# Who computes the low part of the plain weight blocks: VectorE instead of GpSimd, in a split-precision MLP kernel on one core

## The chip, the cores and the metric

The kernel runs on one core of one Trainium2 chip. The metric is the time of one execution in device microseconds; lower is better. Engines go by the names of the profile: PE (TensorE), DVE (VectorE), ACT (ScalarE), POOL (GpSimd), SP (SyncE, which here only starts transfers).

## What is computed

The input x is 2 sequences of 1024 tokens with 256 features. First each sequence gets a residual linear layer picked by an id; then an MLP layer with three branches: one expert picked by a second id and two shared ones, mixed by a gate. Cut to what matters:

```python
x = x + einsum('bsd,bdh->bsh', x, W[cat_ids]) + b[cat_ids][:, None, :]

s0 = relu(x @ swi[0]) @ swo[0]          # 256 -> 1024 -> 256
s1 = relu(x @ swi[1]) @ swo[1]
h  = relu(einsum('bsd,bdf->bsf', x, wi[type_label]))
eo = einsum('bsf,bfd->bsd', h, wo[type_label])
gate_in = concatenate([eo[:, 0], s0[:, 0], s1[:, 0]], axis=-1)
w  = softmax(relu(gate_in @ g1) @ g2)[:, :, None, None]
x  = x + eo * w[:, 0] + s0 * w[:, 1] + s1 * w[:, 2]
```

## The kernel before

**Precision.** Each fp32 operand of a matmul is split in two: a high part (a cast to the fp32r type) and a low part (the operand less its high part). A product is three matmuls: high x high, high x low, low x high (`three`, L747). A matmul has 128 rows and columns of weights and 512 tokens that move.

**Tiling.** The MLP runs as 24 groups j = 0 to 23: six passes (a branch and a pair of 512-token tiles) of four groups, each with 256 of the 1024 hidden features. The first two groups (`direct`) compute the hidden features plainly. From j = 2 on (`DIRECT`) a group uses a Strassen-like scheme: seven products (`product(j, n)`, L863, n = 1 to 7) of weight blocks or sums of them with token parts or sums of them. Products 1, 6, 7, 4 add up in the PSUM bank `chain`, and after 1, 6 and 7 ACT copies the bank to SBUF (`keep(j, 0..2)`, L391, tile `kept`). DVE adds such a copy to three other products (`add_kept`, L533): product 2 (bank `left`, add 0), product 5 (from bank `right` to bank `corner`, add 2), and `right` again after product 3 (add 1). The four hidden tiles are then `left`, `chain`, `corner` and `right`. ACT writes each one's high part with ReLU (`hidden_hi`, L398, tile `h_hi`) and DVE its low part (`hidden_lo`, L527, `h_lo`).

**PE's order** (L946 to L959) is fixed: in group j it runs product 1, product 2, output 0 of group j - 1, product 6, product 5, output 1, product 7, outputs 2 and 3, product 4, product 3, outputs 4 to 7. An output is again three matmuls. That makes 15 products of three matmuls for each group. Product 6 waits for keep(j, 0), product 4 for keep(j, 2), and product 3 for add 2, which has to read `right` before product 3 adds to it (L882, L896, L900).

**Weights.** SP loads group j's block (128 x 1024) into `staged[j % 2]` (L203); it waits (L262) until the block of group j - 2 has been split entirely. The columns 0 to 895 (`PLAIN`) are the output weights and three blocks of the first matrix, used as they are; four sums of blocks, s1 to s4, are made by POOL behind column 1024 (L304 to L309; the second needs none, the third needs the first, and the fourth the third). ACT casts the 896 plain columns (`split_hi`, L367, the cast at L372) and the 512 columns of the sums (`split_hi_sums`, L374, L376) into `m_hi[j % 3]`. POOL computes the low parts `m_lo`: the plain 896 columns at L311, the sums at L313. In the profile nearly all POOL subtractions have the helper's line L290, and DVE's two-tensor subtractions L516.

**ACT's order** in group j (L461 to L507) is keep 0, the plain cast of group j + 1, keep 1, `hidden_hi` of `left`, the cast of the sums of j + 1, keep 2, `hidden_hi` of `corner`, `chain` and `right`. The plain cast waits until the outputs of group j - 2 are done (L370; slots of `m_hi`), which PE finishes just ahead of product 1 of group j. **DVE's order** (L682 to L732) is add 0, `hidden_lo` of `left`, add 2, `hidden_lo` of `corner`, add 1, `hidden_lo` of `chain` and `right`. **POOL's order** (L348 to L355) is, for each group, the four sums, the plain low part, the low part of the sums.

Some groups carry more. POOL makes the four token sums `t_raw` of the next pair behind groups 3, 5 and 9 of its own order (`pair_sums`) and their low parts `t_lo` behind 4, 7 and 11 (`split_sums`). DVE splits token parts at the end of group 2 (`part_lo`, three instructions), and works on the gate in groups 5, 9, 13, 17 (`gate_partial`), 18 and 19; at the end of groups 19 to 22 it adds two finished 128 x 1024 tiles into the result (`add_tile`, L607). In group 20 and 21 it has accumulated banks to add as well (`add_acc`). ACT copies four small tiles for the gate at the end of group 18 (L502).

Of the kernel before, what the change touches and what calls it, by code (L numbers as in the profile page):

```python
# [6 lines left out]
F32 = mybir.dt.float32  # L7
# [39 lines left out]
def build(nc, x_t, cat_w, cat_b, mlp_w, ids, g1, g2, out_t):  # L47
# [7 lines left out]
    with ExitStack() as ctx:  # L55
# [89 lines left out]
        row1_hi_ready = sem("row1_hi_ready")  # L145
        row1_split = sem("row1_split")
        m_split = sem("m_split")
        direct_done = sem("direct_done")
        chain_done = sem("chain_done")
        left_done = sem("left_done")  # L150
# [64 lines left out]
            return DIRECT + j + 1 if j < DIRECT else 2 * j + 2  # L215


        def before(j, each):
            return (j - DIRECT) * each

# [13 lines left out]
        @block.sync  # L234
        def _(sp):
            def load_layer0(b):
                cat = sp.value_load(ids[0:1, b:b + 1])
                for d in range(DC):
                    sp.dma_start(w_raw[:, b, d * D:(d + 1) * D], cat_w[bass.ds(cat, 1), :, d].rearrange("a p n -> p (a n)")
                                 ).then_inc(w_loaded[b][d], 16)  # L240
                if b == 0:
                    first = sp.value_load(ids[0:1, B:B + 1], min_val=0, max_val=EXPERTS - 1)
                    load_wi(sp, bass.ds(first, 1), 0)
                sp.dma_start(bias[:, b, :], cat_b[bass.ds(cat, 1)].rearrange("a p d -> p (a d)")).then_inc(bias_loaded[b], 16)
                return first if b == 0 else None

            first = load_layer0(0)
            for q, (kind, _) in enumerate(PASSES):
                if q == 0:
                    bank = bass.ds(first, 1)  # L250
                elif kind == 0:
                    mlp = sp.value_load(ids[0:1, B + q:B + q + 1], min_val=0, max_val=EXPERTS - 1)
                    bank = bass.ds(mlp, 1)
                else:
                    bank = slice(EXPERTS + kind - 1, EXPERTS + kind)
                for j in range(q * GROUPS, (q + 1) * GROUPS):
                    if j == 0:

                        sp.wait_ge(x_loaded[0][1][DC - 1], 16)
                    if j >= 2:  # L260

                        sp.wait_ge(m_split, second_part(j - 2))  # L262
                    load_group(sp, bank, j)
                    if j == 1:
                        for t in range(HALVES):
                            for d in range(DC):
                                load_x(sp, 1, t, d)
                        load_layer0(1)
                if q == 0:

                    sp.wait_ge(layer0_done, B * HALVES * DC)
                    sp.dma_start(g1_sb[:], g1).then_inc(g_loaded, 16)
                    for d in range(DC):
                        sp.dma_start(g2_sb[:, d, :, :], g2[:, d, :].rearrange("(a c) k -> c a k", c=SQ)).then_inc(g_loaded, 16)

            for b in range(B):
                sp.wait_ge(added[b][0], 3)
                sp.dma_start(out_t[b, :, :, 0:TOK], x1[:, b, 0, :, :]).then_inc(out_written, 16)
            for n, (b, t) in enumerate(PAIRS[PASSES[-1][1]]):
                for d in range(DC):  # L280
                    sp.wait_ge(last_added, n * DC + d + 2)
                    columns = slice(0, TOK // 2 if n * DC + d == 2 * DC - 1 else TOK)
                    sp.dma_start(out_t[b, :, d, t * TOK:(t + 1) * TOK][:, columns], x1_part(b, t, d)[:, columns]
                                 ).then_inc(out_written, 16)
            sp.wait_ge(out_written, 16 * (B + 2 * DC + 1))

        @block.gpsimd
        def _(pool):
# [9 lines left out]
            def split_group(j):  # L298
                raw = staged[:, j % 2, :]
                pool.wait_ge(staged_loaded[j % 2], 16 * (j // 2 + 1))  # L300
                a11, a12, a22, a21 = (raw[:, at:at + P] for at in (A11, A12, A22, RAW_A21))
                s1, s2, s3, s4 = (raw[:, RAW_S + i * P:RAW_S + (i + 1) * P] for i in range(4))
                n = before(j, 4)
                nc.gpsimd.tensor_tensor(s1, a21, a22, ALU.add).then_inc(sums_ready, 1)  # L304
                subtract(s3, a11, a21).then_inc(sums_ready, 1)
                pool.wait_ge(sums_ready, n + 1)
                subtract(s2, s1, a11).then_inc(sums_ready, 1)
                pool.wait_ge(sums_ready, n + 3)
                subtract(s4, a12, s2).then_inc(sums_ready, 1)  # L309
                pool.wait_ge(m_hi_ready, first_part(j))  # L310
                subtract(m_lo[:, j % SLOTS, 0:PLAIN], raw[:, 0:PLAIN], m_hi[:, j % SLOTS, 0:PLAIN].bitcast(F32)).then_inc(m_split, 1)  # L311
                pool.wait_ge(m_hi_ready, second_part(j))
                subtract(m_lo[:, j % SLOTS, S1:SPLIT], raw[:, RAW_S:RAW], m_hi[:, j % SLOTS, S1:SPLIT].bitcast(F32)).then_inc(m_split, 1)  # L313

# [43 lines left out]
        def _(act):  # L358
# [100 lines left out]
            split_hi_sums(DIRECT)  # L459

            for j in range(DIRECT, N):  # L461
                keep(j, 0)
                if j + 1 < N:
                    split_hi(j + 1)
                keep(j, 1)
                hidden_hi(j, 0)
                if j + 1 < N:
                    split_hi_sums(j + 1)
                keep(j, 2)
                if j == KEPT * GROUPS + 3:  # L470

                    act.wait_ge(gate_steps, 7 + B)
                    for i in range(P // SQ):
                        nc.scalar.copy(logits[i * SQ:(i + 1) * SQ, :, :].rearrange("p b k -> p (b k)"), logit_cols[:, 0:B * 3]
                                       ).then_inc(logits_ready, 1)
                if j == 3:
                    t_hi_of(1, 0)
                hidden_hi(j, 2)
                if j == 3:
                    t_hi_of(1, 1)  # L480
                hidden_hi(j, 1)
                hidden_hi(j, 3)
                q = j // GROUPS - 1
                if j % GROUPS == 0 and 0 <= q < KEPT:
                    for d in range(DC):
                        act.wait_ge(outputs_done, acc_done(q, 0, d))
                        nc.scalar.copy(y_part(q, 0, d), acc[0][d][:]).then_inc(y_first, 1)
                if j == 2:
                    for n in range(3, 6):
                        part_hi_of(n)  # L490
                if j == 3:
                    for n in (2, 3):
                        t_hi_of(1, n)
                for pair, first in ((2, 5), (3, 9)):
                    if j in (first, first + 1):
                        for n in range((j - first) * 2, (j - first) * 2 + 2):
                            t_hi_of(pair, n)
                if j == KEPT * GROUPS + 2:

                    act.wait_ge(gate_steps, 2)  # L500
                    for i in range(P // SQ):
                        nc.scalar.copy(gate_all[:, i, :], gate_quarter[i * SQ:(i + 1) * SQ, :]).then_inc(gate_gathered, 1)  # L502
                if j == KEPT * GROUPS + 3:
                    act.wait_ge(neg_max_ready, 1)
                    for b in range(B):
                        nc.scalar.activation(exps[:, b, :], logits[:, b, :], ACT.Exp, bias=neg_max[:, b:b + 1],
                                             accum_out=exp_sum[:, b:b + 1]).then_inc(exps_ready, 1)  # L507
# [6 lines left out]
        def _(dve):  # L514
# [12 lines left out]
            def hidden_lo(j, i):  # L527
                dve.wait_ge(h_hi_ready, 4 * j + nth(j, i))
                nc.vector.scalar_tensor_tensor(out=h_lo[:, j % 2, i, :], in0=hidden[i][:], scalar=0.0,  # L529
                                               in1=h_hi[:, j % 2, i, :].bitcast(F32), op0=ALU.max, op1=ALU.subtract  # L530
                                               ).then_inc(h_split, 1)

            def add_kept(out, product, n):  # L533
                nc.vector.tensor_tensor(out[:], product[:], kept[:, n, :], ALU.add).then_inc(hidden_ready, 1)  # L534
# [146 lines left out]

            for j in range(DIRECT, N):  # L682
                q = (j - 1) // GROUPS - 1
                dve.wait_ge(left_done, before(j, 1) + 1)
                dve.wait_ge(kept_ready, before(j, 3) + 1)
                add_kept(left, left, 0)
# [59 lines left out]
        def _(pe):  # L746
# [116 lines left out]
            def product(j, n):  # L863
# [3 lines left out]
                new_pair = j % GROUPS == 0 or j == DIRECT  # L867
                slot = j % SLOTS
                if n == 1:
                    pe.wait_ge(m_split, first_part(j))  # L870

                    pe.wait_ge(h_split, 4 * (j - 1) + nth(j - 1, 1))
                    if new_pair:
# [4 lines left out]
                if n == 6:  # L878
                    if new_pair:
                        pe.wait_ge(t_split, 4 * pair + 2)  # L880
                    pe.wait_ge(m_split, second_part(j))
                    pe.wait_ge(kept_ready, before(j, 3) + 1)  # L882
                    three(chain, m_hi, S2, slot, *t_sum(pair, 1), False, True).then_inc(chain_done, 1)
                if n == 5:
# [123 lines left out]
```

## Time and profile before

| | |
|---|---|
| median of 3 runs | 268.27 us (268.06 to 268.44) |
| the profiled execution, its own time | 268.48 us |
| its span, first to last instruction | 266.6 us |
| granted TensorE clock, mean | 1.0 |
| busy share PE / DVE / ACT / POOL | 98% / 61% / 56% / 61% |
| PE's share of the chain that ended last | 97% |

The span is the part of the profiled execution that the instructions cover; what lies around it is 268.48 - 266.6 = 1.9 us. A line of a timeline gives start, duration, engine, line of the kernel, operation, output and inputs, shapes and count; a bracket at its end tells how long the engine was idle before it and what ended that. Several equal instructions in a row are merged (x3), and the duration is then that of all of them. PEld is PE loading weights, which goes on beside the matmul before it.

### The profile page before, as it was taken

The numbers are of one execution on the slowest core, as the hardware profiler recorded it, in microseconds if no ns is written. First come the engines' busy times: TensorE is split into PE (matmuls) and PEld (weight loads), VectorE is DVE, ScalarE is ACT, GpSimd is POOL, SyncE is SP. The second block draws the span as 40 slices with busy tenths as digits, with TensorE's granted clock in tenths as the row PEclk, the third lists the DMA queues.
The fourth block names the chain that finished last, engine by engine and source line by source line (L and its number), as shares of the span: only waits on it lengthen the run. The fifth ranks groups of instructions, "written<-read, shape, count | busy, mean of one in ns | idle before, by whom it ended". The sixth has DMA issues, their size and how long they took to land.

```text
span 266.6 us, 3455 instructions
## 1 busy us (share of the span) xinstructions
PE 262.1 (98%) x1158; PEld 217.1 (81%) x1158; DVE 163.4 (61%) x246; ACT 149.9 (56%) x267; POOL 162.2 (61%) x171
## 2 busy tenths in 40 slices
PE   7999999999999999999999999999999999999995
PEld 7788888888888888888888888888888888888884
DVE  3779968635645435654445565345476577985664
ACT  3596457766576555665655744646545755645320
POOL 0269999999958949838944725625626528535000
DMA  5744322012022012102022012022022022000404
GB/s 167 216 168 157 121 79 80 14 69 80 1 81 79 18 61 79 68 16 79 0 79 81 26 53 81 9 71 80 2 79 79 0 79 76 6 0 0 157 4 157
DMA packets 7473, 18.31 MB, mean 69 GB/s; under 512 B 1312, under 2 KB 2080, under 8 KB 7456
## 3 DMA queue, kind: packets, MB, share of 16 engines
q1 hardware_dynamic: 6736, 16.92, 19.2%
q10 hardware_dynamic: 720, 1.18, 1.4%
q8 instruction: 9, 0.15, 0.2%
q14 instruction: 8, 0.07, 0.1%
HBM read 16.00 MB, written 2.10 MB: 68 GB/s over the span
## 4 chain that ended last, share of the span: by engine, by line
PE 97%; DMA 1%; DVE 1%; issue 0%; DVEq 0%
PE acc L750 48%; PE chain L750 23%; PE right L750 12%; PE left L750 6%; PE acc L759 4%; DMA x<-x_t 1%; PE left L805 1%; PE chain L805 1%; PE corner L750 1%; PE corner L805 1%; PE right L805 1%; DVE x_hi L640 0%; DVE x_lo L516 0%; DVE x L741 0%; DVEq L740 0%
## 5 line engine op out<-in xcount | busy, mean ns | idle before, releaser
L290 POOL TENSOR_TENSOR m_lo<-staged,m_hi 128x512 fp32r<-128x512 f32 (+2 forms) x49 | 82.9, 1704 | 76.5 <-ACT m_hi L372 62.5
L750 PE MATMUL acc<-h_lo,m_hi 128*128 128x512 f32 x190 | 73.9, 389 | 0.0
L750 PE MATMUL acc<-h_hi,m_lo 128*128 128x512 f32 x190 | 73.9, 389 | 0.0
L750 PE MATMUL acc<-h_hi,m_hi 128*128 128x512 f32 x190 | 73.9, 389 | 0.0
L396 ACT COPY kept<-chain 128x512 f32<-128x512 f32 x66 | 38.8, 587 | 52.7 <-PE chain L750 52.7
L750 PEld LDWEIGHTS acc<-h_hi,m_hi 128*128 128x128 f32 x190 | 35.7, 188 | 7.5
L750 PEld LDWEIGHTS acc<-h_lo,m_hi 128*128 128x128 f32 x190 | 35.7, 188 | 7.4
L750 PEld LDWEIGHTS acc<-h_hi,m_lo 128*128 128x128 f32 x190 | 35.7, 188 | 7.4
L529 DVE SCALAR_TENSOR_TENSOR h_lo<-left,h_hi 128x512 fp32r<-128x512 f32 x24 | 16.6, 691 | 28.2 <-ACT h_hi L408 28.2
L290 POOL TENSOR_TENSOR staged<-staged 128x128 f32<-128x128 f32 x66 | 31.0, 485 | 1.7
L534 DVE TENSOR_TENSOR left<-left,kept 128x512 f32<-128x512 f32 x22 | 15.3, 695 | 23.3 <-PE left L750 23.3
L529 DVE SCALAR_TENSOR_TENSOR h_lo<-corner,h_hi 128x512 fp32r<-128x512 f32 x24 | 16.6, 690 | 16.3 <-ACT h_hi L408 16.3
L534 DVE TENSOR_TENSOR corner<-right,kept 128x512 f32<-128x512 f32 x22 | 15.4, 698 | 18.2 <-ACT kept L396 18.2
L750 PE MATMUL chain<-t_hi,m_lo 128*128 128x512 f32 x66 | 25.7, 389 | 0.0
L750 PE MATMUL chain<-t_hi,m_hi 128*128 128x512 f32 x66 | 25.7, 389 | 0.0
L750 PE MATMUL chain<-t_lo,m_hi 128*128 128x512 f32 x66 | 25.7, 389 | 0.0
L408 ACT ACTIVATE h_hi<-right 128x512 fp32r<-128x512 f32 x24 | 14.4, 599 | 18.7 <-DVE right L534 18.3
L408 ACT ACTIVATE h_hi<-corner 128x512 fp32r<-128x512 f32 x24 | 14.4, 601 | 18.4 <-DVE corner L534 18.3
L372 ACT CAST m_hi<-staged 128x896 fp32r<-128x896 f32 x22 | 20.8, 944 | 0.0
L529 DVE SCALAR_TENSOR_TENSOR h_lo<-right,h_hi 128x512 fp32r<-128x512 f32 x24 | 16.6, 690 | 3.1 <-ACT h_hi L408 0.3
L290 POOL TENSOR_TENSOR t_lo<-t_raw,t_hi 128x512 fp32r<-128x512 f32 x12 | 15.3, 1294 | 2.5 <-ACT t_hi L415 2.5
L529 DVE SCALAR_TENSOR_TENSOR h_lo<-chain,h_hi 128x512 fp32r<-128x512 f32 x24 | 16.3, 680 | 0.3 <-ACT h_hi L408 0.3
(151 smaller groups left out, 439.8 us busy)
## 6 DMA issues: line engine op xcount, KB each, us to landing
staged<-mlp_w SPq DMA_DIRECT2D x22, 512.0 KB, 3.3
x<-x_t ACTq DMA_DIRECT2D x4, 256.0 KB, 3.6
staged<-mlp_w SPq DMA_DIRECT2D x4, 256.0 KB, 3.2
x<-x_t SPq DMA_DIRECT2D x4, 256.0 KB, 5.0
out_t<-x SPq DMA_DIRECT2D x2, 512.0 KB, 4.8
g_sb<-g SPq DMA_DIRECT2D x1, 768.0 KB, 3.8
out_t<-x SPq DMA_DIRECT2D x3, 256.0 KB, 2.3
w_raw<-cat_w SPq DMA_DIRECT2D x4, 128.0 KB, 2.4
```

The lines of the kernel that those rows point to most:

```text
L290: return nc.gpsimd.tensor_tensor(out, a, b, ALU.subtract)
L372: nc.scalar.copy(m_hi[:, j % SLOTS, 0:PLAIN], staged[:, j % 2, 0:PLAIN]).then_inc(m_hi_ready, 1)
L396: nc.scalar.copy(kept[:, n, :], chain[:]).then_inc(kept_ready, 1)
L408: nc.scalar.activation(h_hi[:, j % 2, i, :], hidden[i][:], ACT.Relu).then_inc(h_hi_ready, 1)
L529: nc.vector.scalar_tensor_tensor(out=h_lo[:, j % 2, i, :], in0=hidden[i][:], scalar=0.0, in1=h_hi[:, j % 2, i, :].bitcast(F32), op0=ALU.ma ...
L534: nc.vector.tensor_tensor(out[:], product[:], kept[:, n, :], ALU.add).then_inc(hidden_ready, 1)
L750: last = nc.tensor.matmul(out[:, columns], half[:, slot, at:at + P], moving[:, columns], start=(start and n == 0), stop=(stop and n == 2), ...
L759: return nc.tensor.matmul(acc[t][d][:], w[:, b, at:at + P], x_part(x, b, t, i), start=start, stop=stop)
L805: return nc.tensor.matmul(hidden[i][:], w[:, 0, at:at + P], moving, start=start, stop=stop, skip_group_check=True)
```

## The change

For all groups from j = 3 on, the low part of the plain 896 columns is computed by DVE (`plain_lo`) and not by POOL. DVE does it for group j + 1 as its first instruction of group j, ahead of add 0. In ACT's order the plain cast of j + 1 moves ahead of keep 0. A new semaphore, `plain_split`, counts these low parts; the count of `m_split` changes with it, and SP's loads and PE's product 1 wait for it. Group 2's plain low part stays on POOL.

```diff
--- before.py
+++ after.py
@@ -145,6 +145,7 @@
         row1_hi_ready = sem("row1_hi_ready")
         row1_split = sem("row1_split")
         m_split = sem("m_split")
+        plain_split = sem("plain_split")
         direct_done = sem("direct_done")
         chain_done = sem("chain_done")
         left_done = sem("left_done")
@@ -215,6 +216,10 @@
             return DIRECT + j + 1 if j < DIRECT else 2 * j + 2
 
 
+        def split_count(j):
+            return second_part(j) if j <= DIRECT else second_part(DIRECT) + j - DIRECT
+
+
         def before(j, each):
             return (j - DIRECT) * each
 
@@ -259,7 +264,9 @@
                         sp.wait_ge(x_loaded[0][1][DC - 1], 16)
                     if j >= 2:
 
-                        sp.wait_ge(m_split, second_part(j - 2))
+                        sp.wait_ge(m_split, split_count(j - 2))
+                        if j - 2 > DIRECT:
+                            sp.wait_ge(plain_split, j - 2 - DIRECT)
                     load_group(sp, bank, j)
                     if j == 1:
                         for t in range(HALVES):
@@ -307,8 +314,9 @@
                 subtract(s2, s1, a11).then_inc(sums_ready, 1)
                 pool.wait_ge(sums_ready, n + 3)
                 subtract(s4, a12, s2).then_inc(sums_ready, 1)
-                pool.wait_ge(m_hi_ready, first_part(j))
-                subtract(m_lo[:, j % SLOTS, 0:PLAIN], raw[:, 0:PLAIN], m_hi[:, j % SLOTS, 0:PLAIN].bitcast(F32)).then_inc(m_split, 1)
+                if j == DIRECT:
+                    pool.wait_ge(m_hi_ready, first_part(j))
+                    subtract(m_lo[:, j % SLOTS, 0:PLAIN], raw[:, 0:PLAIN], m_hi[:, j % SLOTS, 0:PLAIN].bitcast(F32)).then_inc(m_split, 1)
                 pool.wait_ge(m_hi_ready, second_part(j))
                 subtract(m_lo[:, j % SLOTS, S1:SPLIT], raw[:, RAW_S:RAW], m_hi[:, j % SLOTS, S1:SPLIT].bitcast(F32)).then_inc(m_split, 1)
 
@@ -459,9 +467,9 @@
             split_hi_sums(DIRECT)
 
             for j in range(DIRECT, N):
-                keep(j, 0)
                 if j + 1 < N:
                     split_hi(j + 1)
+                keep(j, 0)
                 keep(j, 1)
                 hidden_hi(j, 0)
                 if j + 1 < N:
@@ -529,6 +537,11 @@
                 nc.vector.scalar_tensor_tensor(out=h_lo[:, j % 2, i, :], in0=hidden[i][:], scalar=0.0,
                                                in1=h_hi[:, j % 2, i, :].bitcast(F32), op0=ALU.max, op1=ALU.subtract
                                                ).then_inc(h_split, 1)
+
+            def plain_lo(j):
+                dve.wait_ge(m_hi_ready, first_part(j))
+                subtract(m_lo[:, j % SLOTS, 0:PLAIN], staged[:, j % 2, 0:PLAIN], m_hi[:, j % SLOTS, 0:PLAIN].bitcast(F32)
+                         ).then_inc(plain_split, 1)
 
             def add_kept(out, product, n):
                 nc.vector.tensor_tensor(out[:], product[:], kept[:, n, :], ALU.add).then_inc(hidden_ready, 1)
@@ -681,6 +694,8 @@
 
             for j in range(DIRECT, N):
                 q = (j - 1) // GROUPS - 1
+                if j + 1 < N:
+                    plain_lo(j + 1)
                 dve.wait_ge(left_done, before(j, 1) + 1)
                 dve.wait_ge(kept_ready, before(j, 3) + 1)
                 add_kept(left, left, 0)
@@ -867,7 +882,10 @@
                 new_pair = j % GROUPS == 0 or j == DIRECT
                 slot = j % SLOTS
                 if n == 1:
-                    pe.wait_ge(m_split, first_part(j))
+                    if j == DIRECT:
+                        pe.wait_ge(m_split, first_part(j))
+                    else:
+                        pe.wait_ge(plain_split, j - DIRECT)
 
                     pe.wait_ge(h_split, 4 * (j - 1) + nth(j - 1, 1))
                     if new_pair:
@@ -878,7 +896,7 @@
                 if n == 6:
                     if new_pair:
                         pe.wait_ge(t_split, 4 * pair + 2)
-                    pe.wait_ge(m_split, second_part(j))
+                    pe.wait_ge(m_split, split_count(j))
                     pe.wait_ge(kept_ready, before(j, 3) + 1)
                     three(chain, m_hi, S2, slot, *t_sum(pair, 1), False, True).then_inc(chain_done, 1)
                 if n == 5:
```

## Rows read from the trace of the kernel before

**Rows 1.** The page, busy time by engine.

```profile
PE 262.1 (98%) x1158; PEld 217.1 (81%) x1158; DVE 163.4 (61%) x246; ACT 149.9 (56%) x267; POOL 162.2 (61%) x171
```

**Rows 2.** Windows: length, busy PE, PEld, DVE, ACT, POOL, clock, DMA share, GB/s.

```profile
54.07:64.32 10.25, 10.25 (x46) 8.44 (x46) 4.67 (x7) 6.28 (x11) 10.09 (x11) 1.00 0.17 52
64.32:207.12 142.80, 142.80 (x632) 118.22 (x631) 76.39 (x120) 82.57 (x140) 91.28 (x103) 1.00 0.16 54
```

**Rows 3.** Groups by line and shape: count, busy, mean ns, idle before.

```profile
L290 POOL TENSOR_TENSOR m_lo<-staged,m_hi 128x896 fp32r<-128x896 f32 x22 | 48.5, 2206 | 62.5 <-ACT m_hi L372 62.5
...
L612 DVE SCALAR_TENSOR_TENSOR x<-y,mix,x 128x1024 f32<-128x1024 f32 x8 | 9.9, 1277 | 0.0
...
L516 DVE TENSOR_TENSOR t_lo<-t_raw,t_hi 128x512 fp32r<-128x512 f32 x4 | 5.3, 1392 | 0.0
...
L516 DVE TENSOR_TENSOR t_lo<-x,t_hi 128x512 fp32r<-128x512 f32 x1 | 0.7, 675 | 0.0
...
L372 ACT CAST m_hi<-staged 128x896 fp32r<-128x896 f32 x22 | 20.8, 944 | 0.0
```

**Rows 4.** Timelines of DVE, ACT and PE's weight loads, and the chain, group 20.

```profile
218.15 2.48 DVE L612 SCALAR_TENSOR_TENSOR x<-y,mix,x 128x1024 f32<-128x1024 f32 x2
220.55 0.69 DVE L534 TENSOR_TENSOR left<-left,kept 128x512 f32<-128x512 f32 x1
...
221.83 0.61 ACT L376 CAST m_hi<-staged 128x512 fp32r<-128x512 f32 x1
222.34 0.59 ACT L396 COPY kept<-chain 128x512 f32<-128x512 f32 x1
...
223.03 0.70 DVE L534 TENSOR_TENSOR corner<-right,kept 128x512 f32<-128x512 f32 x1 [0.37 <-ACT kept L396]
...
223.51 0.19 PEld L750 LDWEIGHTS chain<-t_hi,m_lo 128*128 128x128 f32 x1
223.78 0.19 PEld L750 LDWEIGHTS right<-part_hi,m_hi 128*128 128x128 f32 x1
...
224.12 0.68 PE right L750 x3
```

**Rows 5.** Timelines of an ordinary group, group 6 (ACT, then DVE).

```profile
75.24 0.59 ACT L396 COPY kept<-chain 128x512 f32<-128x512 f32 x1 [0.74 <-PE chain L750]
...
75.93 0.70 DVE L534 TENSOR_TENSOR left<-left,kept 128x512 f32<-128x512 f32 x1 [0.87 <-PE left L750]
```

**Rows 6.** Timelines of DVE and POOL, group 2.

```profile
35.80 0.69 DVE L534 TENSOR_TENSOR left<-left,kept 128x512 f32<-128x512 f32 x1
...
39.13 0.70 DVE L534 TENSOR_TENSOR corner<-right,kept 128x512 f32<-128x512 f32 x1 [0.92 <-ACT kept L396]
...
36.28 0.46 POOL L290 TENSOR_TENSOR staged<-staged 128x128 f32<-128x128 f32 x1
```

**Rows 7.** Timeline of DVE, end of group 2 and group 3.

```profile
43.20 3.88 DVE L516 TENSOR_TENSOR part_lo<-x,part_hi 128x512 fp32r<-128x512 f32 x3
47.00 0.69 DVE L534 TENSOR_TENSOR left<-left,kept 128x512 f32<-128x512 f32 x1
...
49.60 0.70 DVE L534 TENSOR_TENSOR corner<-right,kept 128x512 f32<-128x512 f32 x1 [0.50 <-ACT kept L396]
```

**Rows 8.** Timeline of ACT, group 4.

```profile
58.56 0.62 ACT L376 CAST m_hi<-staged 128x512 fp32r<-128x512 f32 x1 [0.65 <-POOL staged L290]
```

**Rows 9.** Timeline of POOL around the start of group 7.

```profile
84.01 2.54 POOL L290 TENSOR_TENSOR t_lo<-t_raw,t_hi 128x512 fp32r<-128x512 f32 x2 [1.25 <-ACT t_hi L415]
```

**Rows 10.** Timeline of ACT, end of group 18 and group 19.

```profile
207.18 0.88 ACT L502 COPY gate_all<-gate_quarter 32x16 f32<-32x16 f32 x4 [1.35 <-DVE gate_quarter L567]
207.97 0.57 ACT L396 COPY kept<-chain 128x512 f32<-128x512 f32 x1
```

**Rows 11.** Timeline of DVE, group 21.

```profile
230.56 0.69 DVE L534 TENSOR_TENSOR left<-left,kept 128x512 f32<-128x512 f32 x1
...
233.08 0.69 DVE L534 TENSOR_TENSOR corner<-right,kept 128x512 f32<-128x512 f32 x1
```

## The prediction, made blind

> **What bounds the kernel now.** I read the page first: PE is busy 262.1 of 266.6 us [rows 1], and the chain of waits is nearly all PE. Then the windows, cut at the starts of the groups: from 64.32 to 207.12 the 14 groups take 142.80 us with PE busy throughout, 10.20 us each, and the clock at its full level; group 4, the longest of all, takes 10.25 [rows 2]. With group 3's 10.22 that makes some 0.07 us too much in all 22 groups. So **there is nothing to win in the groups**, and what lies ahead of group 2 isn't touched. The question is only whether the moved work makes PE wait. POOL's idle time [rows 3] costs nothing, so to free POOL is worth nothing by itself.
>
> **The slack of each wait.** Let S be the start of a group's product 1. Fifteen products of 0.68 us place product 6 at S+2.04, product 4 at S+6.12, product 3 at S+6.80. Group 20 has S = 217.32. There add 2 (`corner`) runs 223.03 to 223.73, and the weight load of product 3 starts at 223.78, 0.05 later [rows 4]. The load before it starts at 223.51, and they come 0.68 / 3 = 0.23 apart, so it was due at 223.74: it has just been held by add 2, and PE hides it, as product 3 still starts at 224.12. I take a release R to let the product start at R + 0.36 (weight load at R + 0.05, and the grid starts one 0.38 ahead of its product; a little overlap is left). So group 20's slack is 224.12 - 224.09 = 0.03 us. The links ahead of it, start to start, from the same rows: add 0 to the cast of the sums 1.28, cast to keep 2 0.51, keep 2 to add 2 0.69. Whatever delays add 0 there, delays product 3.
>
> **Price of the new instruction.** DVE has two instructions that bound it: 128x512 from two SBUF tensors takes 0.675 when alone, 128x1024 takes 1.277 [rows 3]. At 896 columns the line between them gives 1.13, a width of 384/960 us on top of the first 1.08. The next instruction starts some 0.08 before the end (two of 1024 in 2.48 [rows 4]), so add 0 slips by 1.03 us; range 0.95 to 1.10. POOL gives up 2.2 us for each group for it.
>
> A second price: the same 512-wide subtraction takes 1.39 on average while POOL works [rows 3]. So plain_lo may first wait for the running POOL instruction, 0.46 us for one of the sums [rows 6] or 1.3 for a 512-wide one [rows 9], and POOL waits for plain_lo in turn. Bounds for this wait are 0 and 1.3 each time. The Trainium skill (SBUF — State Buffer, Who interferes with whom) says that a DVE instruction with two SBUF inputs and a POOL instruction that reads SBUF exclude each other for a whole instruction. By that rule, the trace agrees: 1.39 against 0.675; if both engines merely slowed down together, groups 2 to 4 would stall by some tenths less.
>
> **The moved cast.** The 896 columns cast takes 0.94 [rows 3], start to start 0.85 (ACT's next instruction starts about 0.1 before the end). It can start when the last output of group j - 2 is done, S+0.04. In an ordinary group (group 6, S = 74.52) keep 0 starts at S+0.72 [rows 5] and then would at S+0.89, end at S+1.48, and let product 6 start at S+1.84: 0.20 before it is due. plain_lo then runs from S+1.03 to S+2.1, add 0 moves from S+1.41 [rows 5] to about S+2.05 and ends at 2.75, and its reader on ACT can't start before keep 1 lets it, about S+3.24. So **in ordinary groups the change costs nothing**; ACT's wait for product 6 and keep 1 covers it, and without that cover it would cost up to 0.64 each. Copies and `gate_partial` (groups 5, 9, 13, 17 and on) fit in too. SP's loads wait for the sums' low part as before; plain_lo is done in the group before, and PE's product 1 needs it a whole group later: nothing for both.
>
> **Where the cover is gone**, each worked out in order, with what came before it added:
> - *Group 2* (S = 33.65). Add 0 is already late, at 35.80, as DVE comes from its token parts, and POOL is making sums, the last from 36.28 [rows 6]. plain_lo gets in ahead of that one, as the one running ends, at 36.30 and holds DVE to 37.30; add 0 +1.50. It eats the room before add 2 (39.13 [rows 6]), which comes at 39.78 and ends at 40.47; product 3 starts at 40.83, due 40.45: **0.38**.
> - *Group 3* (S = 43.85). The tail of group 2 on ACT is 0.6 late, so cast and then keep 0 (45.48 to 46.07) hold product 6 (0.16, contained in what follows). DVE's three `part_lo` end at 47.08 between POOL's instructions, add 0 follows at 47.00, and product 3 has no slack: add 2 ends at 50.30, product 3 is due at 50.65 [rows 7]. Now `part_lo` ends at 47.43, plain_lo waits one sum (0.4) and add 0 starts at 48.75. Through 1.28 + 0.53 + 0.69, add 2 starts at 51.23, ends at 51.93, product 3 at 52.29: 1.64 late in all, **1.26** from this group.
> - *Group 4*. POOL's four `t_lo` of 1.27 each [rows 9] now end at 57.75, since the last two wait for ACT's casts, which are late with group 3, plain_lo gets in after them and keeps the sums of group 5 waiting (58.73 to 60.60). ACT's cast of these sums (58.56 before, released by POOL [rows 8]) comes at 60.65, keep 2 at 61.18, add 2 ends at 62.57, product 3 at 62.93 instead of 62.49: **0.44**.
> - *Groups 7 and 11*. Two `t_lo` end 1.83 after S [rows 9] (S = 84.72); plain_lo comes between them and the sums. Sums end at S+4.68, cast 4.73, keep 2 5.26, add 2 to 6.65, product 3 at S+7.01 instead of 6.80: **0.21 twice**.
> - *Group 19* (S = 207.12). ACT's four small copies end at 208.06, keep 0 follows at 207.97 [rows 10]. With the cast ahead it runs 208.81 to 209.40, product 6 at 209.76 instead of 209.16: **0.60**.
> - *Group 20*. DVE comes from two finished tiles, add 0 at 220.55; it slips by 1.03 with a slack of 0.03: **1.00**.
> - *Group 21*. Same two tiles, then two accumulated banks, all in one row on DVE: add 0 at 230.56, add 2 at 233.08 [rows 11], end 233.77, slack 234.32 - 234.13 = 0.19. DVE is late by 1.63 from group 20 and 1.03 more, PE only by 1.60: 2.66 - 1.60 - 0.19 = **0.87**. In group 22 the two tiles come at S+3.0 with plain_lo, within its room; group 23 has no plain_lo.
>
> Sum: 0.38 + 1.26 + 0.44 + 0.42 + 0.60 + 1.00 + 0.87 = 4.97 us. Added to the profiled execution's own 268.48 (span 266.6 and 1.9 around it) it gives 273.45; that execution is 0.21 above the median 268.27, so **273.2 us**, 1.9% slower. Taken are the middle prices. With DVE's 0.95 and no wait for POOL anywhere, groups 2, 4, 7 and 11 give nothing, group 3 some 0.9, 19 0.4, 20 and 21 1.7: 3.0, 271.3. With one more POOL instruction lost in each of groups 2, 3, 4, 7 and 11, 0.4 on average, 2.0 more: 275.2.
>
> **Rivals.**
> - *Not slower: POOL's relief pays for it.* It acts in groups 2 to 4, where both engines use the SBUF together: DVE's `part_lo` and `t_lo` cost 1.3 each instead of 0.675, and POOL has 2.2 less to do for each group. If DVE's three `part_lo` ran alone they'd gain 2 us against plain_lo's 1.03. It decides as soon as add 0 starts no later than now, or if product 3's real slack is above 1.03. For it: POOL is busy 10.1 of 10.25 us there [rows 2]. Against: POOL then only comes to its token sums at the same time, since the low part of the sums waits for ACT's cast; and in groups 19 to 21 POOL plays no part, and the weight load at 223.78 shows that the slack is gone. It gives 268.27 less up to 0.07: 268.2. The Trainium skill (GPSIMD Engine Reference, Engine selection) wants two-input elementwise work on VectorE; by that rule, the trace agrees on the instruction itself (2.2 against an expected 1.1), but PE doesn't wait for POOL. Chance 3% for no change, 1% for a gain over 0.2%.
> - *Only the full queues count.* POOL's waits vanish, and what stays is groups 3 (0.9 to 1.2), 20 and 21: 3.0 us or less, 270.5 to 271.3. Chance 13%.
> - *The cast ahead of keep 0 costs in every group.* Product 6's room is only 0.20; if ACT starts the cast 0.3 late, 21 groups lose 0.1 each, 2 us more: 275 to 277. Against: the room came out of rows, and ACT idles at the end of most groups. Chance 8%.
> - The change doing something else than it says: `plain_split` counts could hold product 1, but it is a group ahead. Under 1%.
>
> **How the numbers follow.** The forecast (all sites, 271.3 to 275.2) has 74%, the others as given. The range 270.8 to 275.2 leaves out the no-change case, the far end of the third rival and a part of the second. A difference of 0.2%, 0.54 us, is about what a measurement of this kernel can tell from none. Slower 0.96, same 0.03, faster 0.01.
>
> **What would show it.** Each step has its place: groups by the windows should be 10.20 long but for 2, 3, 4, 7, 11, 19, 20, 21 (10.6, 11.5, 10.7, 10.4, 10.4, 10.8, 11.2, 11.1), with the weight load of product 3 starting 0.05 after add 2's end. DVE's 128x896 subtraction should have a mean of 1.1 to 1.3, longest in groups 2 to 4. The forecast is wrong if group 20 stays at 10.20 (then the slack or the price is misread), or if ordinary groups grow (the cast). PE's clock should stay at its full level, as its idle pieces are about 1 us.

## The result and the profile after

The changed kernel takes 272.56 us (median of 4, 272.0 to 272.58) against 268.36 for the kernel before (median of 4): a ratio of 1.014, 95% interval 1.011 to 1.017. It is slower by 4.2 us; 273.2 had been forecast, 4.9 above the 268.27 of the kernel before. The profiled execution took 272.0, the quickest of the four; its span is 270.2 us, 3.6 more than before.

The page's busy times, which answer to [rows 1]:

```profile
PE 263.8 (98%) x1158; PEld 216.6 (80%) x1158; DVE 187.4 (69%) x267; ACT 149.9 (55%) x267; POOL 122.3 (45%) x150
```

POOL lost 40 us, DVE got 24. The windows, cut at the starts of the groups (groups 2, 3, 4, then 5 to 18 together, 19, 20, 21, 22), answer to [rows 2]; the columns are the same:

```profile
33.39:43.59 10.20, 10.20 (x46) 8.45 (x46) 8.23 (x12) 6.46 (x12) 8.48 (x8) 1.00 0.31 103
43.59:54.92 11.33, 10.72 (x46) 8.21 (x46) 9.06 (x11) 7.64 (x14) 9.50 (x10) 1.00 0.13 49
54.92:65.35 10.43, 10.43 (x46) 8.29 (x46) 6.61 (x8) 6.38 (x11) 9.54 (x10) 1.00 0.15 51
65.35:208.22 142.87, 142.87 (x631) 118.19 (x631) 92.18 (x134) 82.98 (x140) 64.00 (x88) 1.00 0.15 52
208.22:219.17 10.95, 10.45 (x46) 8.37 (x46) 6.96 (x17) 7.36 (x20) 3.02 (x5) 1.00 0.15 48
219.17:230.31 11.14, 10.51 (x46) 8.28 (x46) 9.02 (x14) 5.37 (x11) 2.99 (x5) 1.00 0.15 49
230.31:241.37 11.06, 10.70 (x46) 8.29 (x46) 10.20 (x15) 5.30 (x9) 3.00 (x5) 1.00 0.00 0
241.37:251.57 10.20, 10.20 (x46) 8.45 (x46) 8.23 (x11) 5.42 (x9) 1.29 (x1) 1.00 0.00 0
```

Read the first number of each row against 10.20. Twelve of the fourteen groups in the long window are unchanged; groups 7 and 11 (10.24 and 10.23 by the starts of their first products) make its 0.07. The loss stands in groups 3, 4, 19, 20 and 21. From the start of group 2 to that of 23 it adds up to 3.90 us; ahead of group 2, where the kernels are alike, this execution happened to be 0.26 us quicker. The other three executions took 272.56 to 272.58; where their extra half microsecond lies, no trace shows.

Group 20, DVE, ACT and PE's weight loads, to be laid beside [rows 4]:

```profile
219.99 2.48 DVE L625 SCALAR_TENSOR_TENSOR x<-y,mix,x 128x1024 f32<-128x1024 f32 x2
222.39 1.08 DVE L524 TENSOR_TENSOR m_lo<-staged,m_hi 128x896 fp32r<-128x896 f32 x1
223.39 0.69 DVE L547 TENSOR_TENSOR left<-left,kept 128x512 f32<-128x512 f32 x1
...
225.87 0.70 DVE L547 TENSOR_TENSOR corner<-right,kept 128x512 f32<-128x512 f32 x1 [0.37 <-ACT kept L404]
```

```profile
225.88 0.19 PEld L765 LDWEIGHTS chain<-t_hi,m_hi 128*128 128x128 f32 x1 [1.03 <-issue]
...
226.62 0.19 PEld L765 LDWEIGHTS right<-part_hi,m_hi 128*128 128x128 f32 x1 [0.21 <-DVE corner L547]
```

The new instruction takes 1.08 us, 1.00 from start to start. It stands in front of add 0, add 2 ends at 226.57, and the weight load of product 3 starts at 226.62, the same 0.05 behind it. The profile puts the larger idle time, 1.03, down to "issue": product 4's weight load waits there for keep 2, which is late by the same chain.

### The profile page after: what moved, and what is told of

It is laid out like the page before. It is cut to its first block, busy times and chain, and to the rows that moved or that the text cites. A ratio compares the mean times of both kernels' runs of the same rounds, so it can differ in the third digit from the quotient of the medians.

```text
span 270.2 us, 3474 instructions
## 1 busy us (share of the span) xinstructions
PE 263.8 (98%) x1158; PEld 216.6 (80%) x1158; DVE 187.4 (69%) x267; ACT 149.9 (55%) x267; POOL 122.3 (45%) x150
## 4 chain that ended last, share of the span: by engine, by line
PE 73%; DVE 16%; ACT 6%; issue 2%; DMA 1%; SPq 1%; ACTq 0%; DVEq 0%
PE acc L765 37%; PE chain L765 19%; PE right L765 9%; PE left L765 5%; DVE h_lo L537 3%; ACT h_hi L416 2%; PE acc L774 2%; DVE t_lo L524 2%; DVE m_lo L524 2%; DVE x L625 1%; ACT kept L404 1%; DVE x_lo L524 1%; DVE part_lo L524 1%; DVE corner L547 1%; DMA w_raw<-cat_w 1%
## 5 line engine op out<-in xcount | busy, mean ns | idle before, releaser
L297 POOL TENSOR_TENSOR m_lo<-staged,m_hi 128x512 fp32r<-128x512 f32 (+2 forms) x28 | 36.8, 1320 | 119.8 <-ACT m_hi L384 107.3
L524 DVE TENSOR_TENSOR m_lo<-staged,m_hi 128x896 fp32r<-128x896 f32 x21 | 26.4, 1255 | 18.1 <-ACT m_hi L380 18.1
L297 POOL TENSOR_TENSOR staged<-staged 128x128 f32<-128x128 f32 x66 | 33.4, 519 | 1.7
L416 ACT ACTIVATE h_hi<-left 128x512 fp32r<-128x512 f32 x24 | 14.4, 601 | 6.7 <-DVE left L547 6.7
L765 PEld LDWEIGHTS chain<-t_hi,m_hi 128*128 128x128 f32 x66 | 12.4, 188 | 6.6 <-issue 2.4
```

The lines of the kernel that those rows point to most:

```text
L297: return nc.gpsimd.tensor_tensor(out, a, b, ALU.subtract)
L416: nc.scalar.activation(h_hi[:, j % 2, i, :], hidden[i][:], ACT.Relu).then_inc(h_hi_ready, 1)
L524: return nc.vector.tensor_tensor(out, a, b, ALU.subtract)
L765: last = nc.tensor.matmul(out[:, columns], half[:, slot, at:at + P], moving[:, columns], start=(start and n == 0), stop=(stop and n == 2), ...
```

## The experiments

The groups' lengths below are differences between the starts of their first products in each run's trace; what is not named is within 0.05 of 10.20. The times stand against the kernel before on the same chip. The residue is the low part of the plain columns, and "theory" the account that an expectation holds to be true. Diffs are cut to the lines that matter, and `...` stands for lines left out.

### Keep 0 ahead of the cast again

```diff
-                if j + 1 < N:
-                    split_hi(j + 1)
                 keep(j, 0)
+                if j + 1 < N:
+                    split_hi(j + 1)
                 keep(j, 1)
```

> The changed kernel with keep 0 ahead of the plain cast again. Theory (PE waits only where keep 0 or add 0 comes too late): group 19 falls back from 10.95 to 10.20, groups 3, 20 and 21 keep their 11.33, 11.14 and 11.06 within 0.1, ordinary groups stay at 10.20 to 10.25 although plain_lo now starts about 1.2 us later in them. Time 0.7 to 0.8 below the changed kernel, 3.1 to 3.3 above the kernel before. Rival (the moved cast is the cause): back to the kernel before, within 0.3 us.

Measured 272.82 us against 268.39 (1.016, 1.014 to 1.018): 4.4 above the kernel before, not 3.2. Both the theory and its rival miss. Group 3 11.46, 4 10.42, 20 11.44, 21 11.04. Group 19 fell to 10.61, no further, and group 20 grew by 0.30: together they are 22.05 us, against 22.09 in the changed kernel. Groups 7, 9 and 11 now take 10.36, 10.44 and 10.36, 2 10.30 and 18 10.27. DVE shows why in group 19:

```profile
211.67 1.09 DVE L524 TENSOR_TENSOR m_lo<-staged,m_hi 128x896 fp32r<-128x896 f32 x1 [0.66 <-ACT m_hi L380]
212.68 0.69 DVE L547 TENSOR_TENSOR left<-left,kept 128x512 f32<-128x512 f32 x1
```

plain_lo now waits for its cast in every group but 2, 3, 20 and 21, and takes add 0 along: in ordinary groups plain_lo starts 2.17 us after the group's start and not 1.01. What group 19 gains, other groups lose. In sum the moved cast makes 0.2 us of difference here, which the intervals of the two runs (1.014 to 1.018 and 1.011 to 1.017) don't tell from none.

### The cast alone

```diff
+                if j + 1 < N:
+                    split_hi(j + 1)
                 keep(j, 0)
-                if j + 1 < N:
-                    split_hi(j + 1)
                 keep(j, 1)
```

> The kernel before with only the plain cast moved ahead of keep 0; POOL keeps the low parts. Theory: group 19 grows by 0.7 to 0.8 (keep 0 behind four small copies and the cast), all others stay within 0.05; 0.7 to 0.9 above the kernel before. Rival (the moved cast is the cause of most): above 2 us. Rival (cast costs in every group as product 6's room is small): 2 us or more, spread over 21 groups.

Measured 273.27 us (1.018, 1.017 to 1.020): 4.9 above the kernel before, and more than the whole change. I had expected 0.8. The first rival's mark (above 2 us) is met, though not its meaning for the whole change, since putting the cast back there gained nothing. The second rival's sum fits and its place doesn't: the loss isn't spread. Group 19 11.23, 20 12.00, 21 11.93, and 14 and 18 10.31 and 10.45. DVE and POOL at the start of group 20:

```profile
219.25 4.34 DVE L612 SCALAR_TENSOR_TENSOR x<-y,mix,x 128x1024 f32<-128x1024 f32 x2
223.51 0.69 DVE L534 TENSOR_TENSOR left<-left,kept 128x512 f32<-128x512 f32 x1
```

```profile
219.53 2.98 POOL L290 TENSOR_TENSOR m_lo<-staged,m_hi 128x896 fp32r<-128x896 f32 x1 [3.83 <-ACT m_hi L372]
```

DVE's two tile additions, which read two SBUF tensors each, take 4.34 instead of 2.48 us [rows 4]. POOL's 896-column subtraction is released 1.1 us sooner by the moved cast, 0.28 after the start of the first addition instead of 1.39, so while that one runs; it waits for that one's end (2.98 instead of 2.1 for the instruction), and the second addition then waits for all of it. Before, POOL was released when the second had already begun. The Trainium skill (SBUF — State Buffer, Who interferes with whom) has this as an exclusive hold of the shared ports, for a whole instruction, by whichever issues first. The trace agrees: 4.34 - 2.48 = 1.86 us is one POOL instruction of 2.1 us less 0.3.

### The same, but early only in groups 2 to 18

```diff
+                early = j < KEPT * GROUPS + 3
+                if j + 1 < N and early:
+                    split_hi(j + 1)
                 keep(j, 0)
-                if j + 1 < N:
+                if j + 1 < N and not early:
                     split_hi(j + 1)
```

> The kernel before with the plain cast ahead of keep 0 in groups 2 to 18 alone. In the run with the cast moved everywhere, POOL's 896-column subtraction started between the two add_tile instructions of DVE in groups 20 and 21 and the second waited for it (4.34 us for two instead of 2.48). Theory (that exclusion made 1.8 us in each, and the cast behind four copies the 1.0 of group 19): groups 19 to 21 back to 10.20, group 14 and 18 keep their 10.31 and 10.45; 0.2 to 0.6 above the kernel before. Rival (an early cast costs through ACT in every group): most of the 4.9 stays.

Measured 268.87 us against 268.40 (1.0016, 0.9996 to 1.0036). Group 14 10.31, 18 10.45, 19 10.24, 20 10.22, 21 10.20. So 4.4 of the 4.9 us (4.5 by the groups) came from the early cast in groups 19 to 21 alone, as the theory had it: 3.5 in groups 20 and 21, where the additions collide with POOL, and 1.0 in group 19. An early cast is free in the other groups but 14 and 18. There `gate_partial`, also with two SBUF inputs, meets the same POOL instruction: four of them take 4.12 us together around the start of group 14 in this run, against 2.25 in the kernel before.

```profile
157.02 4.12 DVE L556 SCALAR_TENSOR_TENSOR gate_part<-g_sb,y,gate_part 128x256 f32<-128x256 f32 x4
```

### Residue behind add 0

```diff
-                if j + 1 < N:
-                    plain_lo(j + 1)
                 dve.wait_ge(left_done, before(j, 1) + 1)
                 dve.wait_ge(kept_ready, before(j, 3) + 1)
                 add_kept(left, left, 0)
+                if j + 1 < N:
+                    plain_lo(j + 1)
```

> The changed kernel with plain_lo behind add 0 instead of ahead of it. Theory: group 20 returns to 10.20, since add 0 is on time again and DVE has room behind it; group 21, one unbroken row on DVE, still loses 0.8; group 19 0.75 (cast); group 3 still loses 0.5 to 0.95, but now through POOL, whose sums wait for plain_lo; group 4 0.2. 2.2 to 2.8 above the kernel before. Rival (a microsecond more on DVE costs wherever it stands): groups 20 and 3 as in the changed kernel, 3.9 above. Rival (sharing of the SBUF has no part): group 3 within 0.2 of 10.20.

Measured 270.18 us (1.0066, 1.005 to 1.008): 1.8 above, less than the 2.2 to 2.8 expected. Group 20 10.25, 21 10.97, 19 10.95, 4 10.41, 7 10.24 and 11 10.23, as the theory had it; group 3 10.31, where 10.7 to 11.15 had been expected. That miss accounts for the difference, and it meets the mark of the rival in which sharing the SBUF plays no part. That the sharing does play one is shown by the run with the cast alone and by group 7 of the changed kernel, below, not by this run. A microsecond of the same work on the same engine, one instruction later, costs 2.4 us less. In group 21, where DVE has no gap between add 0 and add 2, little changed: 10.97 against 11.06.

### Only time on DVE, POOL keeps its work

```diff
+            def plain_read(j):
+                dve.wait_ge(m_hi_ready, first_part(j))
+                nc.vector.tensor_reduce(fill[:, j:j + 1], staged[:, j % 2, 0:PLAIN], AX.X, ALU.add).then_inc(plain_split, 1)
...
+                if j + 1 < N:
+                    plain_read(j + 1)
                 dve.wait_ge(left_done, before(j, 1) + 1)
```

with the cast ahead of keep 0, and SP's loads waiting for it as well.

> The kernel before with the cast moved and, at plain_lo's place, a DVE reduction over the same 896 columns that waits for the same cast and has a single SBUF tensor as input; its result isn't used, POOL still computes all low parts. Theory (add 0 late by the length of what stands ahead): groups 20 and 21 grow by 0.8 to 1.0 each, group 3 by about 1, group 19 by 0.75; group 4 by 0 to 0.1, since here POOL's sums aren't held up; 3.3 to 3.9 above the kernel before. Rival (two SBUF inputs beside POOL are the cause): groups 3 and 4 at 10.2; rival (POOL's lost work matters): nothing like this sum.

Measured 276.61 us (1.032, 1.029 to 1.035): 8.2 above, twice what I had written, since I had set it before I knew of the tile additions. Against the run with only the cast moved it is 3.3 more. Group 3 11.02: a DVE microsecond ahead of add 0 alone makes 0.8 there, which the rival of two inputs excludes. The reduction beside POOL, in group 3:

```profile
46.41 1.07 DVE L538 TENSOR_REDUCE fill<-staged 128x1 f32<-128x896 f32 x1
```

```profile
45.89 1.87 POOL L293 TENSOR_TENSOR staged<-staged 128x128 f32<-128x128 f32 x3
```

1.07 us with POOL busy, and POOL's sums at 1.87 as before: with one SBUF input the two don't hold each other up. All 21 reductions took 1.07 to 1.09 us, the three with POOL idle 1.07. In groups 14 and 18 (11.32 and 11.46) and 20 (14.56) the reduction adds to the collisions of the run with only the cast moved; 19 takes 11.17. Group 21 stays at 10.20, where growth had been expected: after the long stall of group 20 its add 0 starts 2.82 us after the group's start, against 4.09 in the changed kernel. Group 20 has a further item, PE's clock, told below.

### Every plain_lo twice

```diff
                          ).then_inc(plain_split, 1)
+                dve.wait_ge(plain_split, 2 * (j - DIRECT) - 1)
+                subtract(m_lo[:, j % SLOTS, 0:PLAIN], staged[:, j % 2, 0:PLAIN], m_hi[:, j % SLOTS, 0:PLAIN].bitcast(F32)
+                         ).then_inc(plain_split, 1)
```

with the counts of the waits doubled.

> The changed kernel with every plain_lo done twice in a row. Theory (cost only beyond the slack of add 0, which starts at S+2.0 in ordinary groups and may start until about S+3.2): groups 6, 8, 10, 12, 13, 15 to 17 stay within 0.1 of 10.20 though each has 1.05 us more on DVE; groups 3, 20, 21 grow by 0.9 to 1.1 each over the changed kernel, 2, 4, 7, 11 by 0.5 to 1.0, 22 by about 0.8, 5, 9, 14, 18, 19 by 0.1 to 0.5: 6 to 10 above the changed kernel. Rival (DVE's total load counts): each of the 21 groups grows by about 1.05, 22 above it. Rival (POOL and the SBUF count): only groups up to 11 grow.

Measured 283.59 us against 268.40 (1.056, 1.054 to 1.059): 11.0 above the changed kernel, a little over the 6 to 10. Groups 6, 8, 10, 12, 13, 15, 16 and 17 take 10.20, each with 1.1 us more on DVE. Over the changed kernel, group 2 grew by 0.95, 3 by 2.86, 4 by 0.17, 5 by 0.46, 7 and 11 by 0.93 and 0.95, 9 by 0.37, 14 and 18 by 0.54 and 0.66, 19 by 0.31, 20 by 1.38, 21 by 1.13, 22 by 0.84. That is the list of where the slack of add 0 ends. Neither total load nor POOL's early groups describe it. Two groups were misjudged: 4 grew less than the 0.5 expected, and some 1.6 of group 3's 2.86 is PE's clock, told below.

### Residue behind add 2, keep 0 first

plain_lo's place ahead of add 0 is gone, and keep 0 stands ahead of the cast as in the first experiment.

```diff
                 add_kept(corner, right, 2)
+                if j + 1 < N:
+                    plain_lo(j + 1)
                 hidden_lo(j, 2)
```

> The changed kernel with keep 0 ahead of the cast again and plain_lo behind add 2, where DVE waits about 0.7 us for ACT in most groups. Theory (only a late add 0, add 2 or keep 0 costs): groups 3, 19 and 21 lose at most 0.2, group 20 at most 0.3 (its tail on DVE is 0.2 late), others none but 0.1 where POOL's token work holds plain_lo (4, 6, 8, 10): 0.3 to 0.9 above the kernel before, and not below it, as PE has no idle time to give back. Rival (a microsecond more of two-input work on DVE costs wherever it stands, as POOL's use of the SBUF is delayed): 3 us or more above.

Measured 269.70 us against 268.40 (1.004, 1.001 to 1.006): 1.3 above, more than expected but 2.9 below the changed kernel. Groups 3, 4 and 5 10.51, 10.43 and 10.32, 7 10.26, 14 10.30, 19, 20 and 21 10.51, 10.65 and 10.32: 3, 19 and 20 lost 0.1 to 0.15 more than the theory allowed, and 5 and 14 were not in it. At group 20 POOL's first sum is held up in its turn, 1.31 instead of 0.46 us.

### Residue behind add 0, keep 0 first

> The previous experiment's place right behind add 0, now with keep 0 ahead of the cast. Theory: group 19 loses nothing (its 0.75 came from the cast ahead of keep 0), group 20 nothing, group 21 still 0.8 (unbroken row on DVE), groups 3 and 4 0.1 to 0.3 through POOL's sums; 0.9 to 1.4 above the kernel before. Rival (group 19's loss is plain_lo's): 19 stays at 10.9, 1.8 above.

The edit is that of "Residue behind add 0" with the first experiment's order on ACT. Measured 269.71 us against 268.40 (1.004, 1.003 to 1.006): 1.3 above, inside the expectation. The profiled execution had a granted clock of 0.76, so no group is read from it; that group 19 is what went is argued from the 0.5 us between this and the run with the residue behind add 0 alone, not shown.

### POOL keeps the residues of groups 4, 5, 21 and 22

```diff
+POOL_KEEPS = (4, 5, 21, 22)
...
-                if j == DIRECT:
+                if on_pool(j):
                     pool.wait_ge(m_hi_ready, first_part(j))
...
-                if j + 1 < N:
+                if j + 1 < N and not on_pool(j + 1):
                     plain_lo(j + 1)
```

with the counts of both semaphores to match; `on_pool(j)` is true for 2 and these four.

> The changed kernel, but POOL keeps the plain low part of groups 4, 5, 21 and 22, so DVE has no plain_lo in groups 3, 4, 20 and 21, the four that lost most by it; the cast stays ahead of keep 0. Theory: groups 3 and 4 back to 10.2 to 10.3, 19 stays at 10.95, but groups 20 and 21 do not heal: POOL's 896-column subtraction gets between the two add_tile instructions again, as when only the cast was moved, and they take 11.8 to 12.0; 4.0 to 4.8 above the kernel before. Rival (exclusion plays no part, only the place of plain_lo): 20 and 21 at 10.2, 0.8 to 1.0 above.

Measured 274.10 us against 268.70 (1.020, 1.018 to 1.022): 5.4 above, more than the 4.0 to 4.8 expected. Groups 20 and 21 12.01 and 11.92, 19 10.98, as expected; the rival is out. Groups 2 and 3 are at 10.33 and 10.39 and 5 at 10.96, which I had not expected. POOL has 2.1 us more to do just ahead of its token sums in group 4. The trace shows this reaching PE: from there on POOL is busy almost without a gap until it has made group 6's sums, 5.25 us after the start of group 5 instead of 4.10 in the changed kernel, and the chain that ended last runs through these instructions. No run moved that work alone. And with keep 0 ahead of the cast:

> The same four groups left to POOL, and keep 0 ahead of the cast again. Theory: groups 3, 4 and 21 at 10.2 to 10.3, 19 at about 10.6 and 20 at 10.3 to 10.5 (DVE is late from 19), and 7, 9, 11, 14, 18 at the 10.24 to 10.44 of the run with the cast back; 1.2 to 2.0 above the kernel before. Rival: 20 and 21 at 11 or more as before; 3 or more above.

Measured 272.81 us (1.015, 1.014 to 1.017): 4.1 above, where 1.2 to 2.0 had been expected. Group 19 10.62 and 21 10.19 came as the theory had them, and so did 7, 9 and 11 (10.35, 10.43, 10.35); 2 and 3 are at 10.33 and 10.30, 5 at 11.05 much as in the run before, and group 20 took 12.31:

```profile
220.94 4.35 DVE L632 SCALAR_TENSOR_TENSOR x<-y,mix,x 128x1024 f32<-128x1024 f32 x2
225.21 0.69 DVE L554 TENSOR_TENSOR left<-left,kept 128x512 f32<-128x512 f32 x1
```

```profile
222.07 2.13 POOL L304 TENSOR_TENSOR m_lo<-staged,m_hi 128x896 fp32r<-128x896 f32 x1 [4.10 <-ACT m_hi L387]
```

The same instruction in POOL's timeline of the kernel before:

```profile
219.54 4.33 POOL L290 TENSOR_TENSOR m_lo<-staged,m_hi 128x896 fp32r<-128x896 f32 x2 [4.78 <-ACT m_hi L372]
```

There it came 1.39 us after the start of the first tile addition (218.15 [rows 4]), when the second had just begun. Here it is 1.13 after, when the first, 1.20 long from start to start (2.48 less 1.28), is about to end; POOL gets in between, and the second addition waits 1.9 us. Coming out of group 19, DVE is 0.26 us later against ACT: POOL starts 2.2 us after the group's start in both traces, the first addition 1.08 instead of 0.83, and that decides.

## Why the prediction was right, and where its steps missed

**What bounds the kernel.** PE, with nothing to win in the groups: none of the ten experiments was faster than the kernel before.

**Slack and release.** The rule taken from group 20 (weight load 0.05 after the release) holds in the profile after, and the slack of 0.03 with it: add 0 slipped by 1.00 and the group grew by 0.94.

**The price of the instruction.** 1.08 and 1.00 start to start against 1.13 and 1.03. Its mean in the profile is higher, by the waits for POOL:

```profile
L524 DVE TENSOR_TENSOR m_lo<-staged,m_hi 128x896 fp32r<-128x896 f32 x21 | 26.4, 1255 | 18.1 <-ACT m_hi L380 18.1
```

**The sites.** Forecast and measured growth of each:

| group | 2 | 3 | 4 | 7 | 11 | 19 | 20 | 21 | sum |
|---|---|---|---|---|---|---|---|---|---|
| forecast | 0.38 | 1.26 | 0.44 | 0.21 | 0.21 | 0.60 | 1.00 | 0.87 | 4.97 |
| measured | 0.00 | 1.11 | 0.18 | 0.04 | 0.03 | 0.75 | 0.94 | 0.86 | 3.91 |

The terms that missed are those of **groups 2, 4, 7 and 11**, 1.0 us of the sum; they are the wait for POOL, and in group 2 luck as well. There I had plain_lo wait to the end of a running sum, 0.5 us, and hold DVE to S+3.65; it waited 0.27 and add 0 came at S+3.14, so add 2 came within its room (group 2 starts at 33.39 here):

```profile
35.26 1.35 DVE L524 TENSOR_TENSOR m_lo<-staged,m_hi 128x896 fp32r<-128x896 f32 x1
36.53 0.69 DVE L547 TENSOR_TENSOR left<-left,kept 128x512 f32<-128x512 f32 x1
```

The other 0.28 has nothing to do with the wait: DVE came to its place at S+1.87, where it had been S+2.15 in the kernel before. In the run where POOL keeps four groups, DVE's work at this place is the same, but it came there at S+2.10 (S = 34.23), and group 2 took 10.33:

```profile
36.33 1.35 DVE L531 TENSOR_TENSOR m_lo<-staged,m_hi 128x896 fp32r<-128x896 f32 x1
```

So some 0.13 of the 0.38 comes back where DVE isn't early, and the 0.00 is in part the luck of this execution. Group 3's term was 0.15 too large, with plain_lo waiting 0.26 instead of 0.4.

In group 7 (start 85.75) the order was as forecast: plain_lo waits for POOL's last `t_lo`, POOL's first sum for plain_lo:

```profile
86.76 1.78 DVE L524 TENSOR_TENSOR m_lo<-staged,m_hi 128x896 fp32r<-128x896 f32 x1 [1.58 <-ACT m_hi L380]
```

```profile
87.54 1.31 POOL L311 TENSOR_TENSOR staged<-staged 128x128 f32<-128x128 f32 x1
88.82 1.42 POOL L297 TENSOR_TENSOR staged<-staged 128x128 f32<-128x128 f32 x3
```

plain_lo ends at 88.54 and the waiting sum at 88.85, 0.31 later and not the 0.46 that I had added for a whole one: the sum that waited had part of its time behind it. With all four sums done at S+4.49 instead of S+4.68, product 3 was 0.04 late instead of 0.21. Group 4 went likewise: its waiting sum ended 0.32 after plain_lo, and the sums were done at S+4.74 instead of S+4.89. Its term also left out that this group took 10.25 before, and two of the recorded sums are off by 0.02 (51.23 for 51.25, 62.49 for 62.51). **Group 19** was 0.15 too small: the cast starts 0.91 after the first of the four copies, where keep 0 had started 0.79 after it, and the weight load of product 6 starts 0.12 after keep 0's end, not 0.05:

```profile
208.27 0.88 ACT L510 COPY gate_all<-gate_quarter 32x16 f32<-32x16 f32 x4 [1.35 <-DVE gate_quarter L580]
209.18 0.94 ACT L380 CAST m_hi<-staged 128x896 fp32r<-128x896 f32 x1
210.03 0.57 ACT L404 COPY kept<-chain 128x512 f32<-128x512 f32 x1
```

```profile
210.72 0.19 PEld L765 LDWEIGHTS chain<-t_hi,m_hi 128*128 128x128 f32 x1 [0.89 <-issue]
```

**Ordinary groups cost nothing**: so they do, and the doubled residue shows that there was room for another.

**The rivals.** POOL's relief doesn't pay in groups 2 to 4. The full queues of groups 3, 20 and 21 make 2.91 of the 3.91, but group 19 is not one of them, and 272.56 is above that rival's 271.3. The moved cast doesn't cost in every group: the ordinary ones stayed at 10.20. But the prediction's sentence that POOL plays no part in groups 19 to 21 was true only of the change as a whole. The early cast with POOL still at work costs 4.9 us; taking the work off POOL removes that collision. By the medians against the kernel before, the cast alone costs 4.9, the residue on DVE alone 4.4, both together 4.2. The two halves aren't terms of a sum: with the residue on DVE, POOL has nothing left in groups 20 and 21 to put between the additions, and the early cast's harm shrinks to group 19's. The trace of before held the hint, the POOL instruction that was released just after the second tile addition had begun, and the prediction didn't price it.

## What to carry to other kernels

An engine at 60% busy has no room at a given place unless its next consumer has slack there: take the latest start that the consumer's consumer allows, group by group, and price the insertion by what exceeds it. Work placed ahead of the instruction that others wait for costs, the same work one instruction later cost less than half here. When two engines exclude each other for whole instructions, look for pairs that miss each other by a few tenths: moving anything that releases one of them can put a 2 us instruction in front of a short chain.

## What was not expected of the hardware

PE's clock fell in the two runs with the longest stalls. In the run with the reduction PE was idle for 2.48 us in group 20, and the next three microseconds ran at half the granted clock, 1.2 instead of 2.4 GHz; the columns are those of [rows 2]:

```profile
222.00:228.00 6.00, 4.99 (x23) 3.79 (x21) 5.65 (x4) 1.24 (x3) 2.97 (x1) 1.00 0.00 0
...
229.50:232.50 3.00, 3.00 (x7) 2.42 (x8) 2.07 (x4) 1.20 (x2) 2.40 (x5) 0.50 0.43 126
```

```profile
229.47 0.76 PE L759 MATMUL chain<-t_hi,m_hi 128*128 128x512 f32 x1 [2.48 <-ACT kept L399]
230.04 0.63 PE L759 MATMUL chain<-t_lo,m_hi 128*128 128x512 f32 x1
230.46 0.63 PE L759 MATMUL chain<-t_hi,m_lo 128*128 128x512 f32 x1
```

The matmuls come 0.43 us apart instead of 0.23, so six matmuls cost 1.2 us on top of the stall. In the doubled run the same followed on an idle time of 1.87 us in group 3 (2.86 us longer than in the changed kernel, with 1.1 us more on DVE). But a second idle time of the same length, in group 20 of the same run, left the clock at its full level:

```profile
54.93 0.69 PE L768 MATMUL chain<-t_hi,m_hi 128*128 128x512 f32 x1 [1.87 <-ACT kept L404]
...
237.70 0.47 PE L768 MATMUL chain<-t_hi,m_hi 128*128 128x512 f32 x1 [1.87 <-ACT kept L404]
```

From the start of these matmuls to that of the tenth is 3.75 us in group 3 and 2.18 in group 20, so the clock cost 1.6 us. The length of the idle time alone doesn't decide whether it falls; what else does is not shown. After the 1.76 us of the run where POOL keeps four groups and keep 0 comes first, and the 1.49 of the cast alone, the clock stayed at its full level, as in the changed kernel. So a stall's price isn't its length once PE's clock follows.
